# One single-precision product for a quarter of the first batch, and a centring product among the transposes

**Profiler page.** The page is one execution under the profiler, slowest core; times in us unless marked ns, Lnnn a source line. Parts: engine busy times, 40 slices in busy tenths (PEclk is TensorE's granted clock), DMA queues, the critical chain, the costliest instruction groups (busy, mean ns, idle before and its releaser), DMA issues.

```text
span 164.3 us, 2445 instructions; the slowest of 8 cores (163.5 to 164.3 us)
## 1 busy us (share of the span) xinstructions
PE 159.5 (97%) x802; PEld 130.5 (79%) x802; DVE 111.6 (68%) x225; ACT 107.2 (65%) x231; POOL 68.4 (42%) x69
## 2 busy tenths in 40 slices
PE   7999999999999999999999999999999999999990
PEld 6878888888888888888676655678789889999990
DVE  2289689986759668989999999889982133120343
ACT  5569799999788888656599999905761123200241
POOL 5160699969999998977700000231220000000000
PEclk9999999999999999999999999999999999999999
DMA  3779624120306000000000000000000000000003
GB/s 56 251 178 283 225 64 131 66 64 25 102 16 181 2 0 0 0 6 0 0 0 0 0 0 0 4 2 0 0 0 4 0 0 0 4 0 0 0 24 108
DMA packets 4044, 7.38 MB, mean 45 GB/s; under 512 B 448, under 2 KB 1216, under 8 KB 3904
## 3 DMA queue, kind: packets, MB, share of 16 engines
q1 hardware_dynamic: 3888, 7.15, 15.3%
q10 hardware_dynamic: 144, 0.07, 0.1%
HBM read 6.69 MB, written 0.52 MB: 44 GB/s over the span
## 4 chain that ended last, share of the span: by engine, by line
PE 97%; DVE 1%; ACT 0%; issue 0%
PE banks L1076 50%; PE banks L1141 8%; PE banks L1142 8%; PE banks L1145 8%; PE banks L1258 6%; PE banks L1102 3%; PE banks L1107 3%; PE banks L1267 2%; PE banks L1304 1%; PE banks L1196 1%; PE banks L1306 1%; PE banks L1310 1%; PE banks L1090 1%; PE banks L1158 1%; PE banks L1283 1%; PE banks L1096 1%
## 5 line engine op out<-in xcount | busy, mean ns | idle before, releaser
L1141 PE MATMUL banks<-Ah_hi,X_hi 128*128 128x512 f32 x56 | 21.8, 390 | 0.0
L1142 PE MATMUL banks<-Ah_lo,X_hi 128*128 128x512 f32 x56 | 21.8, 390 | 0.0
L815 DVE TENSOR_TENSOR ag_lo<-ag,ag_hi 128x512 fp32r<-128x512 f32 x15 | 17.6, 1175 | 4.6 <-ACT ag_hi L526 3.6
L389 POOL TENSOR_TENSOR X_lo<-X_ring,X_hi 128x512 fp32r<-128x512 f32 x12 | 17.8, 1484 | 6.4 <-DVE ag_lo L815 6.3
L819 DVE BATCH_NORM_STATS2 st<-zT 128x6 f32<-128x512 f32 x28 | 19.1, 682 | 0.2 <-ACT zT L533 0.2
L627 ACT ACTIVATE zT<-zT,small 128x1024 f32<-128x1024 f32 (+1 forms) x18 | 18.5, 1086 | 0.4 <-DVE small L881 0.4
L533 ACT ACTIVATE zT<-banks 128x512 f32<-128x512 f32 x32 | 17.5, 594 | 0.6 <-DVE st L829 0.5
L811 DVE TENSOR_TENSOR ag<-banks,dinv_row 128x512 f32<-128x512 f32 x16 | 11.0, 687 | 7.1 <-PE banks L1145 6.5
L1036 DVE TENSOR_TENSOR V_lo<-banks,V_hi 128x256 fp32r<-128x256 f32 x12 | 4.7, 423 | 15.6 <-ACT V_hi L701 15.6
L1145 PE MATMUL banks<-Ah_hi,X_lo 128*128 128x512 f32 x56 | 15.0, 389 | 0.0
L701 ACT ACTIVATE V_hi<-banks 128x256 fp32r<-128x256 f32 x12 | 4.4, 384 | 16.1 <-PE banks L1076 16.1
(11 more groups left out here) (216 smaller groups left out, 428.1 us busy)
## 6 DMA issues: line engine op xcount, KB each, us to landing
X_ring<-x SPq DMA_DIRECT2D x14, 256.0 KB, 3.0
A_T<-adj_t SPq DMA_DIRECT2D x4, 256.0 KB, 5.4
A_n<-adj SPq DMA_DIRECT2D x1, 1024.0 KB, 8.1
X_own<-x SPq DMA_DIRECT2D x2, 256.0 KB, 4.1
out<-y_out SPq DMA_DIRECT2D x3, 128.0 KB, 1.8
raw<-weights SPq DMA_DIRECT2D x1, 320.0 KB, 4.4
vec<-vectors SPq DMA_DIRECT2D x1, 73.5 KB, 1.9
out<-y_out SPq DMA_DIRECT2D x1, 64.0 KB, 1.6
```

Source lines behind the costliest of these rows:

```text
L389: pool.tensor_tensor(X_lo[:, b % 2], x_tile(b), X_hi[:, b % 2].bitcast(F32), ALU.subtract).wait_op(X_hi_ready, b, GE).then_inc(X_split, 1)
L815: dve.tensor_tensor(ag_lo[:, b % 2], ag_32[:, b % 2], ag_hi[:, b % 2].bitcast(F32), ALU.subtract).wait_op(ag_hi_ready, b + 1, GE).then_inc ...
L1141: pe.matmul(bank[b % 2], X_hi[:, b % 2, k], Ah_hi[:, t], start=t == 0, stop=False)
L1142: pe.matmul(bank[b % 2], X_hi[:, b % 2, k], Ah_lo[:, t], start=False, stop=False)
```

**Old kernel.**

| | before |
|---|---|
| time, median of 3 | 165.76 us |
| the profiled execution's own time | 165.93 us |
| its span on the slowest core (1) | 164.3 us |
| spans of all cores | 163.5 to 164.3 us |
| granted TensorE clock, all cores | 0.995 to 1.000 |
| busy: PE, VectorE (DVE), ScalarE (ACT), GpSimd (POOL) | 97%, 68%, 65%, 42% |
| chain that ended last | PE 97%, DVE 1% |
| of it, the products of the first two batches (L1107) | 3% |

**Computes.**

```python
# first layer: normalized graph convolution, batch norms over all 16 x 512 rows
A_norm = adj + eye(512)
deg = sum(A_norm, axis=0) + sum(A_norm, axis=1) - diagonal(A_norm)
dinv = rsqrt(deg)
A_hat = A_norm * dinv[:, None] * dinv[None, :]
agg = einsum('nm,bmd->bnd', A_hat, x)
h = relu(batchnorm(agg.reshape(-1, 128) @ W1.T + b1, g1, be1))      # 256 wide
x = layernorm(x + batchnorm(h @ W2.T + b2, g2, be2).reshape(x.shape))
# second layer: eight Euler steps; the kernel works with powers of R = w diag(clip(d)) w.T / 8
h = x @ fc_in_w.T + fc_in_b
for _ in range(8):
    f = sigmoid(alpha)[:, None] * 0.5 * (einsum('nm,bmd->bnd', adj, h) - h) + h @ (w * clip(d) @ w.T) - h + x0
    h = h + f / 8
x = layernorm(x + h)
```

**Patch.** For batch 0, A^T's first quarter stays unscaled and in single precision: VectorE scales batch 0's first 128 x 128 of X by dinv (x0_scaled), and one single-precision product takes the place of the three split ones. GpSimd therefore makes X_lo of batch 0 for three quarters only, and after the fourth diagonal. Ah_hi is made in another order, with quarter 2 on VectorE and 1, 3, 0 on ScalarE. The centring product g_mul(0) goes between A^T's second and third transposes, where it waits for VectorE's copy of R's powers, and that copy goes ahead of the first row sum. The `wake_clock` products among the transposes (three) are gone, and one of the two ahead of them.

```diff
+        RAW = 1
+
+        AH_HI_ORDER, AH_LO_ORDER = (1, 3, 0), (1, 2, 3, 0)
+
+        def ah_high(t):
+            return (Ah2_hi_ready, 1) if t == 2 else (Ah_hi_ready, AH_HI_ORDER.index(t) + 1)
+
+        def ah_low_ready(t):
+            return Ah_ready, AH_LO_ORDER.index(t) + 1
...
-                if t == T - 1:
-                    pool.tensor_tensor(X_lo[:, 0], x_tile(0), X_hi[:, 0].bitcast(F32), ALU.subtract).wait_op(
-                        X0_hi_ready, 1, GE).then_inc(X0_split, 1)
                 pool.tensor_tensor(diag, diag, ident[:], ALU.add).then_inc(eye_added, 1)
+            pool.tensor_tensor(X_lo[:, 0, RAW * D:], x_tile(0)[:, RAW * D:], X_hi[:, 0, RAW * D:].bitcast(F32),
+                               ALU.subtract).wait_op(X0_hi_ready, 1, GE).then_inc(X0_split, 1)
...
-            for t in range(1, T):
+            for t in AH_HI_ORDER:
                 act.activation(Ah_hi[:, t], A_T[:, t], ACT.Copy, scale=dinv[:, t:t + 1]).wait_op(
                     eye_added, t + 1, GE).then_inc(Ah_hi_ready, 1)
...
-            row_sums(0)
             r_powers(2)
-            for part in range(1, T):
+            for part in range(T):
                 n = row_sums(part)
             dve.wait_ge(colsum_ready, T)
             dve.reduce_sum(deg, deg_parts.rearrange("p part u -> p u part"), AX.X).wait_op(
                 dve_link, n, GE).then_inc(deg_ready, 1)
 
             dve.reciprocal(dinv, sd).wait_op(sd_ready, 1, GE).then_inc(dinv_ready, 1)
-            dve.wait_ge(eye_added, 1)
-            dve.tensor_scalar(Ah_hi[:, 0], A_T[:, 0], dinv[:, 0:1], None, ALU.mult).wait_op(
-                dinv_ready, 1, GE).then_inc(Ah0_hi_ready, 1)
+            dve.wait_ge(x_arrived(0)[0], 16)
+            for t in range(RAW):
+                dve.tensor_scalar(x0_scaled[:, t], x_tile(0)[:, t * D:(t + 1) * D], dinv[:, t:t + 1], None,
+                                  ALU.mult).wait_op(dinv_ready, 1, GE).then_inc(x0_scaled_ready, 1)
+            dve.tensor_scalar(Ah_hi[:, 2], A_T[:, 2], dinv[:, 2:3], None, ALU.mult).wait_op(
+                eye_added, 3, GE).then_inc(Ah2_hi_ready, 1)
 
             def ah_low(t):
                 dve.scalar_tensor_tensor(out=Ah_lo[:, t], in0=A_T[:, t], scalar=dinv[:, t:t + 1],
                                          in1=Ah_hi[:, t].bitcast(F32), op0=ALU.mult, op1=ALU.subtract).wait_op(
-                                             *(Ah_hi_ready, t) if t else (Ah0_hi_ready, 1), GE).then_inc(Ah_ready, 1)
-
-            for t in range(T):
+                                             *ah_high(t), GE).then_inc(Ah_ready, 1)
+
+            for t in AH_LO_ORDER:
                 ah_low(t)
...
+                pe.wait_ge(eye_added, RAW)
+                for k in range(RAW):
+                    pe.matmul(bank[0], x0_scaled[:, k], A_T[:, k], start=k == 0, stop=False).wait_op(
+                        x0_scaled_ready, k + 1, GE)
                 pe.wait_ge(X0_hi_ready, 1)
-                product(0, 0, X_hi, Ah_hi, Ah0_hi_ready, 1, start=True)
-                product(0, 1, X_hi, Ah_hi, Ah_hi_ready, 1)
-                product(0, 0, X_lo, Ah_hi, X0_split, 1)
-                product(0, 1, X_lo, Ah_hi)
-                product(0, 2, X_hi, Ah_hi, Ah_hi_ready, 2)
+                product(0, 1, X_hi, Ah_hi, *ah_high(1))
+                product(0, 1, X_lo, Ah_hi, X0_split, 1)
+                product(0, 2, X_hi, Ah_hi, *ah_high(2))
                 product(0, 2, X_lo, Ah_hi)
-                product(0, 0, X_hi, Ah_lo, Ah_ready, 1)
-                product(0, 3, X_hi, Ah_hi, Ah_hi_ready, 3)
+                product(0, 1, X_hi, Ah_lo, *ah_low_ready(1))
+                product(0, 3, X_hi, Ah_hi, *ah_high(3))
                 product(0, 3, X_lo, Ah_hi)
-                product(0, 1, X_hi, Ah_lo, Ah_ready, 2)
-                product(0, 2, X_hi, Ah_lo, Ah_ready, 3)
-                product(1, 0, X_hi, Ah_hi, X_hi_ready, 1, start=True)
-                product(1, 1, X_hi, Ah_hi)
-                product(0, 3, X_hi, Ah_lo, Ah_ready, 4, stop=True).then_inc(agg_done, 1)
+                product(0, 2, X_hi, Ah_lo, *ah_low_ready(2))
+                product(1, 1, X_hi, Ah_hi, X_hi_ready, 1, start=True)
                 product(1, 2, X_hi, Ah_hi)
+                product(0, 3, X_hi, Ah_lo, *ah_low_ready(3), stop=True).then_inc(agg_done, 1)
                 product(1, 3, X_hi, Ah_hi)
-                for k in range(T):
-                    product(1, k, X_hi, Ah_lo)
+                product(1, 0, X_hi, Ah_hi, *ah_high(0))
+                for k in AH_LO_ORDER:
+                    product(1, k, X_hi, Ah_lo, *ah_low_ready(k))
                 product(1, 0, X_lo, Ah_hi, X1_split, 1)
...
                     pe.wait_ge(center_ready, 1)
+                    pe.wait_ge(R_ready, 3)
                     pe.matmul(dst, R_pow[:, 0], R_pow[:, a:z].rearrange("p m d -> p (m d)"), start=True,
                               stop=True).then_inc(F_mm, 1)
...
             r_power(1)
-            wake_clock(2)
+            wake_clock(1)
             pe.wait_ge(id_ready, 1)
             for t in range(T):
                 pe.wait_ge(adj_t_in[t], 16)
                 transposed(bank[A_TR_BANKS[t]], A_T[:, t])
                 if t == 0:
                     r_power(2)
-                elif t < T - 1:
-                    wake_clock(T - 1 - t)
+                elif t == 1:
+                    g_mul(0)
             r_power(3)
             pe.wait_ge(c_ready, 1)
             spread(bank[3], c_n).then_inc(c_row_mm, 1)
-            g_mul(0)
             pe.wait_ge(dinv_ready, 1)
             spread(bank[5], dinv).then_inc(dinv_row_mm, 1)
             aggregate_first_two()
```

More of the change, by code:

```diff
@@ L159, in gnn_core @@
         f_32 = at("f_32", 83.5, [P, D])
+        x0_scaled = at("x0_scaled", 72, [P, 1, D])
         idle_left, idle_right = (nc.const_aps.tensor(0.0, (P, n), F32).bitcast(F32R) for n in (P, N))
@@ L204, in gnn_core @@
             "A_tr", "colsum_ready", "eye_added", "deg_ready", "sd_ready", "dinv_ready"))
-        Ah0_hi_ready, Ah_hi_ready, Ah_ready, dinv_row_mm, dinv_row_ready = (sem(n) for n in (
-            "Ah0_hi_ready", "Ah_hi_ready", "Ah_ready", "dinv_row_mm", "dinv_row_ready"))
+        Ah2_hi_ready, Ah_hi_ready, Ah_ready, dinv_row_mm, dinv_row_ready = (sem(n) for n in (
+            "Ah2_hi_ready", "Ah_hi_ready", "Ah_ready", "dinv_row_mm", "dinv_row_ready"))
+        x0_scaled_ready = sem("x0_scaled_ready")
         al_ready, c_ready, c_row_mm, c_row_ready = (sem(n) for n in (
@@ L350, in _ @@
                     sp.wait_ge(X0_split, 1)
+                    sp.wait_ge(x0_scaled_ready, 1)
                 elif b == RING + 1:
```

**Outcome.** Run time stayed within half a per cent, up by 0.19%.

The changed kernel takes 166.19 us (median of 20 runs, 165.72 to 166.38) against 165.81 us for the kernel before in the same job (20 runs, 165.48 to 166.23): ratio 1.0019, 95% interval 1.0012 to 1.0025. It is 0.3 us slower, a small loss but outside the noise. Four runs beside the experiments (three of the kernel before) took over 187 us with a lower clock on one half of the chip, and all medians, means and ratios leave them out.

A forecast was written before the change was run, and what follows sets the result against it. TensorE was taken to bound the kernel: +0.18 us net in the aggregation, dinv's spread at 11.85 to 12.0 against 11.98 us, so the aggregation ends 0.05 to 0.2 us later. Predicted 165.9 us, range 165.3 to 166.6.

The forecast's parts named there:

- most likely within 0.2%: Whole kernel: time within 0.2% of the kernel before, chance 0.46.
- the 0.86 us moved off the path: Centring goes from between the two spreads to between the transposes; dinv comes later, so the 0.86 us are spent waiting.
- net +0.18 us: First two batches' aggregation: three products removed, 0.68 us, one single-precision product added, 0.86 us.
- Nothing behind it stalled: After the aggregation: no stall; VectorE's low part of the first aggregate, needed 0.45 us into the hidden products, just makes it.
- what the placement does to the start of the products: Spread of dinv ahead of the first two batches' products: starts at 11.85 to 12.0 us against 11.98 before.
- transposes 0.45 us sooner: A^T's first transposes: about 0.45 us earlier, putting VectorE's copy of R's powers at about 7.87 us.
- The rival for a faster kernel: Copy and row sums early enough for dinv at 11.5, end 0.3 us sooner, 165.45 us; faster by over 0.2%: 0.22.
- The rival for a much slower one: TensorE's new gaps, about 0.9 us in all, cost its full rate for a while, 167 us; slower by over 0.2%: 0.32.

The follow-up runs named there:

- the product alone: Changed kernel with centring back between the spreads, idle products back and first row sum ahead of the copy; single-precision product and new quarter order stay: 166.01 us, 1.0004.
- the placement alone: Kernel before with centring among the transposes, copy of R's powers ahead of the first row sum, four idle products gone, split products kept: 166.20 us, 1.0017.

**Why the prediction was right in its range and too mild in its middle.**

The main cause of the loss is the new place of R's centring product. Its 0.86 us stand ahead of A^T's third transposes, whose row sums dinv waits for. With that product alone put back behind the first spread the kernel took 165.68 us (0.9983 of the time before) against 166.19 (1.0019): 0.36%, 0.6 us, lie in this one move. With it left in place but only 16 columns wide the kernel took 165.55 us (0.9977), and on cores with nearly the same start the reciprocal came at 10.56 instead of 11.21 us. From VectorE's copy of R's powers to the reciprocal it is 3.92 to 3.94 us in the changed kernel and 3.31 to 3.32 us in either of these two, on the cores where no quarter of A^T was late.

- **Forecast: 165.9 us, 165.3 to 166.6, most likely within 0.2%.** Measured: 166.19 us, +0.19%, interval +0.12 to +0.25%. The range held it, the size was too small: I had +0.14 us on the median before (165.76), the two medians differ by 0.38 us and the ratio makes it 0.3.
- **Forecast: the centring waits for the copy, holds up the third transposes and makes dinv 0.4 to 0.55 us late, so that the 0.86 us moved off the path are spent waiting.** Right, but on the slowest core all of it came 0.3 to 0.5 us sooner than forecast (the copy at 7.40 us where I had 7.87, dinv at 11.53 where I had 11.8 to 11.95). In the profiles the reciprocal starts at 11.14 us in the median of the cores instead of 10.62, +0.52; TensorE is idle for 0.42 us ahead of the spread of dinv, and the spread starts 0.07 us later than before in spite of the move.
- **Forecast: the new product costs 0.86 us and the others 0.228 each, net +0.18 us.** Right as a sum: from the first product to the first hidden one core 0 shows 17.63 - 11.99 = 5.64 us where I had 5.65. The Trainium skill ("FP8 and Floating Point Precision", TensorE Precision Notes) says that true FP32 takes four passes through the array; the trace agrees, with 0.86 us against 0.228 for an fp32r product of the same 512 columns, 3.8 times as much. From the spread's start to the first hidden product the medians went from 5.92 to 6.13 us. But not the product alone makes this stretch longer: with the placement alone, and the split products kept, it was 6.10 us and the kernel took 166.20 us, as much as with the whole change. From the spread to the third split product core 0 then took 1.06 us instead of 0.90, in wait for the scaled copies of A^T as I read it. With the product alone the stretch was 6.10 us too. I had taken the product as the only reason; there are two, and they replace each other. Nothing behind it stalled, as forecast: from the first hidden product to the end of the span it is 146.4 us in the median both before and after.
- **The term that was mis-sized: what the placement does to the start of the products.** I read it from the one core that the profile's page shows, where the spread started at 11.98 us before, and put it at 11.85 to 12.0 after, a change of -0.13 to +0.02. Over the eight cores the median went from 11.39 to 11.46, +0.07, which with +0.2 behind it makes +0.27 where I had 0.05 to 0.2. The reciprocal of the kernel before lay between 10.18 and 11.22 us; that core was the latest. Its TensorE also came last to its full rate: idle products are 0.43 us apart there until about 7 us, which is the 1.2 GHz level, while on core 0 they are 0.22 to 0.23 apart from about 4.2 us on. So I had counted from a core that isn't like the others. Also, from dinv's readiness to the spread it is 0.13 to 0.14 us where I had counted 0.05.
- **Not seen: the idle products that were taken out were a gain by themselves.** Left out of the kernel before with nothing else changed, they gave 165.52 us (0.9980, interval 0.9971 to 0.9988). I had counted on transposes 0.45 us sooner; the medians are 6.18 before and 5.94 us after. The three products among the transposes, which hold back the third and fourth, seem to matter more, but no run left them out by themselves. With all four left out the first transposes are 0.09 us sooner in the median (6.09), and the product behind the fourth 0.25 us (8.98 instead of 9.23). So the change is a gain of 0.2% and a loss of 0.36% in one, with 0.0 to 0.1% for the product.
- **The rival for a faster kernel, dinv at 11.5 us and 165.45 us:** dinv was there at 11.53 us on the slowest core and at 11.32 in the median, so the condition was met, and the kernel still wasn't faster, since in the median of the cores dinv had been there at 10.62 + 0.18 = 10.80 before.
- **The rival for a much slower one, that TensorE's new gaps cost it its full rate, 167 us:** it didn't happen. After the gap of 0.42 us the next single-precision product of 512 columns took 0.86 us (12.28 to 13.14 us on core 7), the same as without a gap. The centring product took 0.93 us behind its gap of 0.24 us (7.85 to 8.78 on core 0) and 0.86 on cores without that gap, far from the doubling that the lower level would mean. (The windows of core 1 of the kernel before show a granted clock of 1.00 even from 4 to 6 us, where products stand 0.43 us apart, so the distances are the better witness.) The Trainium skill ("TensorE: Matmul & The Clock Gate", Wait — 56ns, not 53.3ns?) has 426.7 ns from start to start for 512 columns at 1.2 GHz and 215.7 at 2.4; the trace agrees with the first (0.425) and has 0.228 for the second, which is the figure that counts here.

One thing stays open: whether the copy of R's powers ahead of the row sums costs anything. With the first row sum ahead of it again, the reciprocal came 0.26 us sooner in the medians of the two profiles, and the times were 165.64 us (0.9991 of the time before, in a job of its own) and 165.68 (0.9983).

**What to carry to other kernels.**

Before work is moved off the last stretch of a path into an earlier "free" place, follow what waits behind that place: here the chain to dinv ran through the very transposes that the product was put in front of. It saved 0.44 us at the end and cost 0.61 there. Put such filler behind the last instruction that feeds the chain, not between two of them. Read a stretch from all cores, since the page's core may be the odd one (its reciprocal came at 11.22 us, the median at 10.62), and test each part of a mixed change alone: here the only gain found lay in what was left out.

**What the runs showed of the hardware that I had not expected.**

- The moment at which TensorE's products go from 0.43 to 0.22 us apart (512 columns, fp32r) differs between cores of one execution by nearly 3 us: in the kernel before from about 4.2 us on core 2 to about 7 us on core 1, with TensorE at work from 1.1 us on both. The first hidden product came at 17.00 and 17.90 us there, while the fourth quarter of A^T had landed by 8.18 and 8.61 (where ScalarE begins to sum it).
- The last four idle products weren't needed. With them left out (those ahead of them stayed), and a gap of 0.40 us in their place on core 5, the product behind it took 0.86 us (512 columns, single precision), and the kernel was 0.2% faster.
